# One-hot matrices of an attention loop built on GpSimd instead of VectorE, with the index scatters around it redistributed

## The chip, the cores and the metric

One NeuronCore of one Trainium2 chip runs the kernel. The metric is device time in microseconds (us), the median of three executions of the kernel before. Engines: PE is TensorE (PEld its weight loads), DVE is VectorE, ACT is ScalarE, POOL is GpSimd, SP is the engine that only issues transfers.

## What is computed

A graph of 3125 nodes with 256 features goes through four pairs of a graph layer and a feed-forward layer, with a residual after each. The graph has 53125 directed edges (`src`, `dst`), and the last layer has 32768 edges of its own. Cut to what the change touches:

```python
# second graph layer: a transformer over edges, 8 heads of 32
scores = einsum(Q[dst], K[src]) * SCALE
w = exp(scores - attn_max[dst]); attn_sum = zeros.at[dst].add(w)
out = zeros.at[dst].add(V[src] * w)      # att1; divided by attn_sum afterwards
out = layernorm(residual + out @ Wo + b) # out1
out = layernorm(out + gelu(out @ w1) @ w2)   # net1, ln1b
# third graph layer (weighted sum by src): sum2, head2; its feed-forward: route2, net2, ln2b
# last feed-forward layer: a GAT gate over 32768 edges, grouped by dst (needs the by_dst3 table)
```

## The kernel before, in words

Nodes lie on 125 partitions in 25 tiles. The kernel is a chain of stages; each `Stage` has buffers and semaphores of its own and ends with a barrier of all engines, so a stage lasts as long as the engine that ends last in it. Inside a stage each engine runs its own program in order, and the engines meet at semaphores.

**Edge tables.** Sums over edges need the edges ordered by node. The tables `by_dst`, `by_src` and `by_dst3` (for the last layer) hold chunks of 128 edges of one node tile, with a record of four numbers per edge, among them the index of the other node, the lane within the tile and a weight. For `by_src` and `by_dst3` GpSimd writes the records one by one to their places in DRAM: `scatter` (L238) issues one indirect transfer (L247) per 128 edges, 416 for `by_src` and 256 for `by_dst3`, with a wait for older ones every 16. They are hung as side work (`side=`) onto stages of other work, as the lists `SRC_AT` and `DST3_AT` (L2813, L2814) say, and a stage with side work waits at its end until its scatters have landed. When all are written, the stage `collect` (L2965) loads both tables into SBUF, `by_src` from SP and `by_dst3` from ACT. `by_src` is first needed by sum2, `by_dst3` by the GAT gate near the end.

**att1** (`softmax_sum`, L1234) is the sum over edges with softmax weights, 440 chunks in 110 steps of four. A step: VectorE makes four one-hot matrices, edge by lane (`one_hot`, L598, recorded as L601), by comparing an iota row with each edge's lane and multiplying with its weight; TensorE transposes them (L694); ScalarE copies the result (L1284); TensorE multiplies it with the per-node maxima (L1422); VectorE subtracts these from the scores (L1343); ScalarE exponentiates (L1289); VectorE multiplies the value rows with the weights (L1370), which SP has loaded from DRAM (L1315); TensorE multiplies one-hots and messages (L1430); VectorE adds the result to the node sums (L1390). The one-hots are made three steps ahead, into four buffers: those of step k wait for the records staged by ScalarE (`staged`) and for the matrix products of step k-4 (`summed[3]`). In VectorE's program of a step the argument and the four one-hots come first, then four times an addition and a multiplication. Before the loop VectorE clears the sums, and then makes the one-hots of three steps. GpSimd has only side work in att1: the last 166 scatters of `by_src` and the first 210 of `by_dst3`. The other 46 of `by_dst3` stand beside net1. The GAT stage att3 uses the same function without side work.

**The other stages named here.** out1 and head2 are `turn_project` (a projection tile by tile with a norm at its end); net1 and net2 are `network` (dense feed-forward, one and two experts, bound to TensorE); ln1b and ln2b are `gamma_norm` (L2006), which on SP first loads the scale and shift vectors and the weights of its tail (`end.sync`) and later stores its table five tiles at a time (`end.store`). GpSimd does nothing in head2, net2, ln1b and ln2b.

The lines that set the order in att1:

```python
                for k in range(3):
                    for u in range(BATCH):
                        make(Step(0, k), u)          # VectorE, L1397
                ...
                for u in range(BATCH):               # body(st), L1378
                    for part in arguing[u:u + 1]:
                        part()
                    if third is not None:
                        make(third, u)
```

Of the kernel before, what the change touches and what calls it, by code (L numbers as in the profile page):

```python
# [25 lines left out]
P = 125  # L26
# [5 lines left out]
FIELDS = 4  # L32
# [204 lines left out]

def scatter(nc, table, first, count):  # L238

    def program(pool):
        for n in range(first, first + count):
            turn, flight = n // (FLIGHTS * FLIGHT), n // FLIGHT % FLIGHTS
            if n % FLIGHT == 0 and turn > 0:
                pool.wait_ge(table.sent[flight], 16 * FLIGHT * turn)
            pool.indirect_dma_start(table.sorted_d, bass.IndirectOffsetOnAxis(ap=table.row[:, n:n + 1], axis=0),  # L247
                                    table.records[:, n * FIELDS:(n + 1) * FIELDS], None).then_inc(table.sent[flight], 16)
        for flight in range(FLIGHTS):
            issued = sum(n // FLIGHT % FLIGHTS == flight for n in range(first + count))  # L250
            if issued:
                pool.wait_ge(table.sent[flight], 16 * issued)
    return program


def scatters(nc, s, side):
# [6 lines left out]
    return program  # L263


def collect(nc, name, tables):
    transfer(nc, name, [(t.rec[:], t.by_lane()) for t in tables])

# [322 lines left out]
def one_hots(nc, c, out, rec_s, step):  # L591

    for u in range(BATCH):
        ins = one_hot(nc, c, out, rec_s, step, u)
    return ins


def one_hot(nc, c, out, rec_s, step, u):  # L598

    k = u * FIELDS  # L600
    return nc.vector.tensor_scalar(out[step.slot][:, u * 128:u * 128 + P], c["iota"][:, 0:P],  # L601
                                   rec_s[step.slot][:, k + 1:k + 2], rec_s[step.slot][:, k + 2:k + 3],
                                   ALU.is_equal, ALU.mult)
# [629 lines left out]

def softmax_sum(nc, c, name, heads, hd, rec, blk, chunks, acc, per_node, pn, sorted_rows, scores, stored, leaky, side=()):  # L1234

# [9 lines left out]
    with Stage(nc, name) as s:  # L1245
# [23 lines left out]

        program = scatters(nc, s, side)  # L1270
        with s.block() as block:
# [31 lines left out]

            if side:
                @block.gpsimd
                def _(pool):
                    program(pool)

# [10 lines left out]
            def _(dve):  # L1319
                for sem in (onehots, args, *msgs, *added):  # L1320
                    dve.sem_inc(sem, SLOTS)
                nc.vector.memset(acc[:], 0.0).then_inc(zeroed, 1)
                dve.wait_ge(zeroed, 1)

                def make(st, u):
                    if u == 0:
                        dve.wait_ge(staged, 2 * st.k + 2)
                        dve.wait_ge(summed[BATCH - 1], done(st, SLOTS))
                    ins = one_hot(nc, c, oh, rec_s, st, u)
                    if u == BATCH - 1:  # L1330
                        ins.then_inc(onehots, 1)
# [43 lines left out]
                def body(st):  # L1375
                    later, third = st.ahead(1, steps), st.ahead(3, steps)
                    arguing = argue(later) if later is not None else []
                    for u in range(BATCH):  # L1378
                        for part in arguing[u:u + 1]:
                            part()  # L1380
                        if third is not None:
                            make(third, u)
                    tiles = tiles_of(nc, dve, mybir.EngineType.DVE, blk, st)
                    after = st.ahead(1, steps)
                    for u, b in enumerate(tiles):
                        dve.wait_ge(summed[u], done(st))
                        if u > 0:
                            dve.wait_ge(added[u - 1], done(st))
                        to = acc[:, bass.ds(b * wide, wide)]
                        nc.vector.tensor_tensor(to, to, ps_a[:, u * 512:u * 512 + wide], ALU.add).then_inc(added[u], 1)  # L1390
                        if after is not None:
                            if u == 0:
                                ready(after)
                            multiply(after, u)
                    dve.wait_ge(added[BATCH - 1], done(st))

                for k in range(3):  # L1397
                    for u in range(BATCH):
                        make(Step(0, k), u)
# [605 lines left out]

def gamma_norm(nc, c, name, y, gamma, beta, x, tail, side=()):  # L2006

# [3 lines left out]
    with Stage(nc, name) as s:  # L2011
# [6 lines left out]
        end = Tail(nc, c, s, **tail)  # L2018
        program = scatters(nc, s, side)
        with s.block() as block:  # L2020
            @block.sync
            def _(sp):
                sp.dma_start(gb[:, 0:D], gamma.partition_broadcast(P)).then_inc(loaded, 16)
                sp.dma_start(gb[:, D:2 * D], beta.partition_broadcast(P)).then_inc(loaded, 16)
                end.sync(sp)
                end.store(sp)

            if side:
                @block.gpsimd
                def _(pool):  # L2030
                    program(pool)

# [780 lines left out]
SRC_AT = (55, 85, 225, 235, 250)  # L2813
DST3_AT = 210  # L2814


def model(nc, I, out, probes=None):
# [10 lines left out]
    with Stage(nc, "model") as m:  # L2828
# [40 lines left out]
        with Stage(nc, "graph") as g:  # L2869
# [57 lines left out]
            with Stage(nc, "l1g") as s:  # L2927
                y = s.sb("y", [P, T * D])
                attended = s.sb("attended", [P, T * (D + heads)])
                with Stage(nc, "l1e") as s1:  # L2930
# [14 lines left out]
                    softmax_sum(nc, c, "att1", heads, hd, rec_d, blk_d, CH0, attended, best, heads, v_sorted, scores, None, False,  # L2945
                                [(by_src, SRC_AT[4], C0 - SRC_AT[4]), (by_dst3, 0, DST3_AT)])
                with Stage(nc, "l1p") as s1:
# [8 lines left out]
                    def normalise(V, t, buf):  # L2956
# [6 lines left out]
                    network(nc, c, "net1", af, 1, 512, ACT.Gelu, I["L1_gnn_ffn_w1"], I["L1_gnn_ffn_b1"], I["L1_gnn_ffn_w2"],  # L2963
                            I["L1_gnn_ffn_b2"], c["ones"], y, side=[(by_dst3, DST3_AT, C3 - DST3_AT)])
                collect(nc, "collect", [by_src, by_dst3])  # L2965
                gamma_norm(nc, c, "ln1b", y, I["L1_gnn_ln2_g"], I["L1_gnn_ln2_b"], x,
                           tail=dict(src=x, dst=y, table=y_d, weights=chunks_of(I["L1_ffn_Wg"]), row=I["L1_ffn_bg"], wide=8,
                                     finish=copy_logits(8)))

# [10 lines left out]
            with Stage(nc, "l2") as s:  # L2980
                yf = s.sb("yf", [128, DC * N])
                y = s.sb("y", [P, T * D])
                with Stage(nc, "l2g") as s2:
# [6 lines left out]
                                 columns=I["L2_gnn_b"], mid=(chunks_of(I["L2_gnn_W1"]), I["L2_gnn_b1"]), row=I["L2_gnn_b2"],  # L2990
                                 tail=dict(src=x, dst=y, xt=yf))


                with Stage(nc, "l2f") as s2:
                    scores, picked, gate = s2.sb("scores", [P, 8]), s2.sb("picked", [1, 2], I32), s2.sb("gate", [P, T * 2])
                    global_scores(nc, c, "route2", yf, I["L2_ffn_Wr"], I["L2_ffn_br"], 8, capacity, scores)
                    with Stage(nc, "l2p") as s3:
# [12 lines left out]
                    network(nc, c, "net2", yf, 2, 512, ACT.Gelu, I["L2_ffn_W1"], I["L2_ffn_b1"], I["L2_ffn_W2"], I["L2_ffn_b2"],  # L3010
                            gate, y, picked)

# [5 lines left out]
                           tail=dict(src=x, dst=y, xt=yf, weights=chunks_of(I["L3_gnn_W1"]), wide=128,  # L3018
                                     finish=scaled(acc1, 128, inv3), out=acc1, out_table=z1_d))
                segment_sum(nc, c, "sum3a", z1_d, 128, rec_d, blk_d, CH0, acc1, False, clear=False)  # L3020
# [194 lines left out]
```

## Time and profile before

| | us |
|---|---|
| median of 3 runs | 7467.6 (7465.4 to 7475.17) |
| the profiled execution, its own time | 7495.89 |
| its span in the profile | 7493.4 |
| PE, DVE, POOL, ACT busy | 5078.4, 4033.3, 3452.5, 1338.8 |
| mean granted clock of TensorE | 0.753 of full |

The profile is one execution: start and duration of each instruction, and what it waited for. "xN" counts instructions, "idle before" is the time in which the engine stood still ahead of them, with the instruction that ended the wait behind the arrow. "issue" is time in which it waited for nothing that the profile shows, and a "q" behind an engine's name is its sequencer. Durations of neighbours on VectorE overlap by some 0.08 us, so start-to-start times are what a step is made of. The profile has hardly any chain of waits that tells more than the last few microseconds, so stages are read one at a time.

### The profile page before, as it was taken

To read this page: it belongs to the slowest core of one execution; us is meant where nothing else is said; L and a number is where in the kernel's file an instruction comes from. 1 tells how busy PE (TensorE), PEld (TensorE's weight loads), DVE (VectorE), ACT (ScalarE), POOL (GpSimd) and SP (SyncE) were. 2 spreads that over 40 slices of the span, in tenths; PEclk is the share of its full clock that TensorE was granted. 3 is DMA by queue.
4 is the path that set the end of the run, shared out by engine and by line. 5 is a ranking of instruction groups with operands and counts; after the bars stand their busy time and mean duration, and the time that the engine had idled before them with its cause. 6 is when DMAs were issued, how large, how long until landed. Compare 5 with 4: busy or idle time off the path is not lost. (4 is left out here: it accounts for less than half of the span.)

```text
span 7493.4 us, 102368 instructions
## 1 busy us (share of the span) xinstructions
PE 5078.4 (68%) x23864; PEld 3722.8 (50%) x23865; DVE 4033.3 (54%) x12932; ACT 1338.8 (18%) x4519; POOL 3452.5 (46%) x3971
## 2 busy tenths in 40 slices
PE   5774557876888789776994557764443337568965
PEld 3113335555666677455883335453333334347954
DVE  7895553147999999433105554244443331566632
ACT  0000002133333222122221003120010001232111
POOL 3726771116666577211116773017756770571013
PEclk6896778998999999577997777775555555675577
DMA  0003332326666444003553332001121110100045
GB/s 28 2 4 89 104 104 49 120 74 195 212 213 211 141 128 128 21 14 117 192 176 109 105 104 47 11 19 52 52 42 28 26 26 14 14 8 2 0 133 175
DMA packets 326956, 616.47 MB, mean 82 GB/s; under 512 B 93790, under 2 KB 211387, under 8 KB 316560
## 3 DMA queue, kind: packets, MB, share of 16 engines
q0 software_dynamic: 149360, 314.71, 16.0%
q1 hardware_dynamic: 177036, 299.40, 11.9%
q8 instruction: 61, 1.00, 0.1%
q14 instruction: 95, 0.78, 0.0%
q10 hardware_dynamic: 404, 0.59, 0.0%
HBM read 505.74 MB, written 108.70 MB: 82 GB/s over the span
## 5 line engine op out<-in xcount | busy, mean ns | idle before, releaser
L685 PE MATMUL sum_ps<-sum_rows,sum_oh 128*125 128x257 f32 (+1 forms) x1760 | 636.7, 525 | 524.6 <-DMA sum_rows<-z,sum_idx_s 240.2
L685 PEld LDWEIGHTS sum_ps<-sum_rows,sum_oh 128*125 128x125 f32 x1760 | 431.9, 257 | 728.6 <-issue 452.1
L585 POOL DMA_INDIRECT sum3a_rows<-z,sum3a_idx_s x440 | 418.0, 950 | 590.2 <-ACT sum3a_rec_s L571 457.6
L247 POOL DMA_INDIRECT sorted_by_src<-graph_by_src_records,graph_by_src_row x416 | 438.5, 1054 | 398.9 <-POOLq L61 162.7
L1129 DVE TENSOR_REDUCE scores_top<-scores_ps 125x8 f32<-125x1024 f32 x440 | 534.3, 1216 | 43.1 <-PE scores_ps L1203 22.0
L1017 POOL DMA_INDIRECT scores_rows<-kv,scores_idx_s x440 | 419.4, 953 | 256.0 <-issue 193.1
L585 POOL DMA_INDIRECT sum3b_rows<-z2t,sum3b_idx_s x440 | 417.0, 948 | 189.7 <-issue 117.4
L585 POOL DMA_INDIRECT sum_rows<-z,sum_idx_s x440 | 417.4, 949 | 157.2 <-issue 129.1
L585 POOL DMA_INDIRECT sum_rows<-y,sum_idx_s x440 | 418.0, 950 | 145.2 <-issue 126.1
L685 PE MATMUL sum3a_ps<-sum3a_rows,sum3a_oh 128*125 128x128 f32 x880 | 225.9, 437 | 343.3 <-DMA sum3a_rows<-z,sum3a_idx_s 321.2
L685 PE MATMUL sum3b_ps<-sum3b_rows,sum3b_oh 128*125 128x64 f32 x880 | 211.6, 421 | 354.4 <-DMA sum3b_rows<-z2t,sum3b_idx_s 266.3
L1199 PE MATMUL scores_ps<-scores_far,scores_away 128*125 128x512 bf16 x880 | 349.0, 397 | 140.0 <-DVE scores_top L1129 138.2
L685 PEld LDWEIGHTS sum3a_ps<-sum3a_rows,sum3a_oh 128*125 128x125 f32 x880 | 195.0, 326 | 374.1 <-issue 326.9
L685 PEld LDWEIGHTS sum3b_ps<-sum3b_rows,sum3b_oh 128*125 128x125 f32 x880 | 193.0, 326 | 373.0 <-issue 179.5
L1430 PE MATMUL att_ps_a<-att_msg,att_oh 128*125 128x264 f32 (+1 forms) x1440 | 372.3, 405 | 4.1 <-DVE att_msg L1370 4.1
L1203 PEld LDWEIGHTS scores_ps<-scores_turned,scores_select 128*125 128x125 bf16 x3520 | 337.1, 139 | 70.9 <-issue 1.9
L1203 PE MATMUL scores_ps<-scores_turned,scores_select 128*125 128x128 bf16 x3520 | 349.4, 222 | 0.0
L247 POOL DMA_INDIRECT sorted_by_dst<-model_by_dst_records,model_by_dst_row x256 | 253.6, 991 | 197.8 <-issue 197.8
L2371 POOL MEMSET disp_upto<- 125x125 f32 x3 | 0.6, 203 | 705.3 <-ACTq L2368 705.3
L1430 PEld LDWEIGHTS att_ps_a<-att_msg,att_oh 128*125 128x125 f32 x1440 | 292.4, 251 | 34.3 <-issue 4.4
L665 DVE TENSOR_TENSOR l2g_acc<-l2g_acc,sum_ps 125x256 f32 x440 | 184.8, 420 | 227.6 <-PE sum_ps L685 179.9
L812 POOL DMA_INDIRECT max_rows<-gat,max_idx_s x280 | 264.2, 944 | 91.0 <-issue 78.4
(642 smaller groups left out, 11723.1 us busy)
## 6 DMA issues: line engine op xcount, KB each, us to landing
net1r_w<-in_L_ffn_W SPq DMA_DIRECT2D x64, 1024.0 KB
v_sorted<-scores_rows SPq DMA_DIRECT2D x110, 512.0 KB, 4.6
att_rows<-v_sorted SPq DMA_DIRECT2D x110, 512.0 KB
net_w<-in_L_ffn_W SPq DMA_DIRECT2D x60, 512.0 KB
net_w<-in_L_ffn_w SPq DMA_DIRECT2D x16, 1024.0 KB
out<-net1r_y SPq DMA_DIRECT2D x32, 256.0 KB, 6.4
out<-net_y SPq DMA_DIRECT2D x28, 256.0 KB, 4.0
sum_rows<-y,sum_idx_s POOLq DMA_INDIRECT x440
```

The costliest lines, as they stand in the source:

```text
L247: pool.indirect_dma_start(table.sorted_d, bass.IndirectOffsetOnAxis(ap=table.row[:, n:n + 1], axis=0), table.records[:, n * FIELDS:(n + 1) ...
L585: pool.indirect_dma_start(rows[st.slot][:].rearrange("p (u f) -> p u f", u=BATCH)[:, u, 0:width], None, table, bass.IndirectOffsetOnAxis(a ...
L665: nc.vector.tensor_tensor(to, to, ps[st.slot % 2][:, u * 512:u * 512 + wide], ALU.add).then_inc(added if last else adds, 1)
L685: ins = nc.tensor.matmul(ps[st.slot % 2][:, u * 512:u * 512 + wide], oh[st.slot][:, u * 128:u * 128 + P], rows[st.slot][:, u * wide:(u + 1 ...
L812: pool.indirect_dma_start(rows[st.slot][:, u * stride:(u + 1) * stride], None, table, bass.IndirectOffsetOnAxis(ap=idx_s[st.slot][:, u:u + ...
L1017: pool.indirect_dma_start(rows[st.slot][:].rearrange("p (u f) -> p u f", u=BATCH)[:, u, :], None, kv_table, bass.IndirectOffsetOnAxis(ap=i ...
L1129: V.tensor_reduce(top[st.slot % 2][:, u * heads:(u + 1) * heads], ps[u % 2][:].rearrange("p (h e) -> p h e", e=EC), AX.X, ALU.max).then_in ...
L1199: nc.tensor.matmul(ps[u % 2][:, bank * 512:(bank + 1) * 512], away[st.slot][:, u * 128:u * 128 + P], far[:], start=True, stop=False, skip_ ...
L1203: ins = nc.tensor.matmul(ps[u % 2][:, h * EC:(h + 1) * EC], select[:, at:at + P], turned[st.slot % 2][:], start=False, stop=h % 4 == 3, sk ...
L1430: nc.tensor.matmul(ps_a[:, u * 512:u * 512 + wide], oh[st.slot][:, u * 128:u * 128 + P], msg[st.slot][:, u * wide:(u + 1) * wide], start=T ...
L2371: nc.gpsimd.memset(upto[:], 1.0).then_inc(made, 1)
```

## The change

The transformer's softmax loop has its one-hots made by GpSimd: `softmax_sum` now takes one side part, and its GpSimd program makes the four one-hots of a step, then issues one or two scatters from the fifth step on, spread evenly over the rest. The semaphore `onehots` is now counted by GpSimd. att1 keeps 166 scatters of `by_src` and loses all of `by_dst3`. Those stand beside net1 (60), head2 (80) and net2 (116). The collect stage is gone: ln1b fetches `by_src` and ln2b `by_dst3`, on SP between `end.sync` and `end.store`. att3 has no side part and keeps its one-hots on VectorE.

```diff
+def scatter_one(nc, pool, table, n):
+    turn, flight = n // (FLIGHTS * FLIGHT), n // FLIGHT % FLIGHTS
+    if n % FLIGHT == 0 and turn > 0:
+        pool.wait_ge(table.sent[flight], 16 * FLIGHT * turn)
+    pool.indirect_dma_start(table.sorted_d, bass.IndirectOffsetOnAxis(ap=table.row[:, n:n + 1], axis=0),
+                            table.records[:, n * FIELDS:(n + 1) * FIELDS], None).then_inc(table.sent[flight], 16)
+def scatter_end(pool, table, upto):
+    for flight in range(FLIGHTS):
+        issued = sum(n // FLIGHT % FLIGHTS == flight for n in range(upto))
+        if issued:
+            pool.wait_ge(table.sent[flight], 16 * issued)
...
@@ softmax_sum
-            if side:
+            if side is not None:
                 @block.gpsimd
                 def _(pool):
-                    program(pool)
+                    pool.sem_inc(onehots, SLOTS)
+                    table, first, count = side
+                    sent = 0
+                    for k in range(steps):
+                        st = Step(k // SLOTS, k % SLOTS)
+                        pool.wait_ge(staged, 2 * st.k + 2)
+                        pool.sem_inc(go, 1)
+                        pool.wait_ge(summed[BATCH - 1], done(st, SLOTS))
+                        pool.sem_inc(go, 1)
+                        for u in range(BATCH):
+                            ins = one_hot(nc.gpsimd, c, oh, rec_s, st, u)
+                        ins.then_inc(onehots, 1)
+                        while k >= 4 and sent < count and sent * (steps - 4) < count * (k - 3):
+                            scatter_one(nc, pool, table, first + sent)
+                            sent += 1
+                    scatter_end(pool, table, first + count)
...
-                for sem in (onehots, args, *msgs, *added):
+                for sem in (args, *msgs, *added):
                     dve.sem_inc(sem, SLOTS)
+                if not hosted:
+                    dve.sem_inc(onehots, SLOTS)
...
-                        if third is not None:
+                        if third is not None and not hosted:
                             make(third, u)
...
-                for k in range(3):
+                for k in range(0 if hosted else 3):
...
@@ gamma_norm
                 end.sync(sp)
+                sp.dma_start(fetch.rec[:], fetch.by_lane()).then_inc(fetched, 16)
                 end.store(sp)
+                sp.wait_ge(fetched, 16)
...
-DST3_AT = 210
+DST3_AT = (60, 140)
...
@@ model: att1, net1, collect, ln1b
-                                [(by_src, SRC_AT[4], C0 - SRC_AT[4]), (by_dst3, 0, DST3_AT)])
+                                (by_src, SRC_AT[4], C0 - SRC_AT[4]))
-                            I["L1_gnn_ffn_b2"], c["ones"], y, side=[(by_dst3, DST3_AT, C3 - DST3_AT)])
-                collect(nc, "collect", [by_src, by_dst3])
+                            I["L1_gnn_ffn_b2"], c["ones"], y, side=[(by_dst3, 0, DST3_AT[0])])
...
+                                     finish=copy_logits(8)), fetch=by_src)
@@ model: head2, net2, ln2b
+                                 tail=dict(src=x, dst=y, xt=yf), side=[(by_dst3, DST3_AT[0], DST3_AT[1] - DST3_AT[0])])
+                            gate, y, picked, side=[(by_dst3, DST3_AT[1], C3 - DST3_AT[1])])
+                                     finish=scaled(acc1, 128, inv3), out=acc1, out_table=z1_d), fetch=by_dst3)
```

## Rows read from the trace of the kernel before

**Rows 1.** Groups by line, loop of att1: count, busy us, mean ns, idle before and its releaser
```profile
L1430 PE MATMUL att_ps_a<-att_msg,att_oh 128*125 128x264 f32 x880 | 243.1, 423 | 3.0 <-DVE att_msg L1370 3.0
...
L694 PE MATMUL att_ps_t<-model_ident,att_oh 128*125 128x128 f32 x428 | 75.9, 302 | 38.6 <-DVE att_oh L601 38.4
...
L1390 DVE TENSOR_TENSOR l1g_attended<-l1g_attended,att_ps_a 125x264 f32 x440 | 184.9, 420 | 1.1 <-DVE l1g_attended L1390 0.6 <-issue 0.2
L1370 DVE TENSOR_TENSOR att_msg<-att_rows,att_msg 128x256 f32<-128x256 f32 x440 | 182.8, 416 | 6.7 <-ACT att_msg L1289 6.7
L601 DVE TENSOR_SCALAR att_oh<-model_iota,att_rec_s 128x125 f32<-128x125 f32 x428 | 121.5, 359 | 1.6
...
L247 POOL DMA_INDIRECT sorted_by_dst<-model_by_dst_records,model_by_dst_row x195 | 195.2, 1001 | 62.7 <-issue 62.7
L247 POOL DMA_INDIRECT sorted_by_src<-graph_by_src_records,graph_by_src_row x151 | 152.2, 1008 | 46.0 <-issue 45.7 <-DMA sorted_by_src<-graph_by_src_records,graph_by_src_row 0.3
```

**Rows 2.** Timeline of VectorE, one step of att1: start us, us, engine, line, operation
```profile
2726.74 0.19 DVE L1343 TENSOR_TENSOR att_arg<-l1e_scores,att_ps_n 128x32 f32<-128x32 f32 x1
2726.94 1.11 DVE L601 TENSOR_SCALAR att_oh<-model_iota,att_rec_s 128x125 f32<-128x125 f32 x4
2727.97 0.42 DVE L1390 TENSOR_TENSOR l1g_attended<-l1g_attended,att_ps_a 125x264 f32 x1
...
2730.76 0.19 DVE L1343 TENSOR_TENSOR att_arg<-l1e_scores,att_ps_n 128x32 f32<-128x32 f32 x1
```

**Rows 3.** Timeline, end of att1 and first work of the next stage
```profile
3026.07 0.43 DVE L1390 TENSOR_TENSOR l1g_attended<-l1g_attended,att_ps_a 125x264 f32 x1 [0.21 <-DVE l1g_attended L1390]
...
3044.60 0.96 POOL L247 DMA_INDIRECT sorted_by_dst<-model_by_dst_records,model_by_dst_row  x1 [0.30 <-issue]
...
3053.22 0.36 DVE L2953 TENSOR_SCALAR l1p_inv<-l1g_attended 125x200 f32<-125x200 f32 x1 [26.73 <-PEq L61]
```

**Rows 4.** Timeline, start of att1
```profile
2551.69 1.03 POOL L247 DMA_INDIRECT sorted_by_src<-graph_by_src_records,graph_by_src_row  x1 [14.51 <-POOLq L61]
...
2560.18 1.22 PE L694 MATMUL att_ps_t<-model_ident,att_oh 128*125 128x128 f32 x4 [12.09 <-DVE att_oh L601]
...
2570.95 1.43 DVE L1370 TENSOR_TENSOR att_msg<-att_rows,att_msg 128x256 f32<-128x256 f32 x4 [6.70 <-ACT att_msg L1289]
```

**Rows 5.** Timeline of GpSimd, in the first stage and in the score stage
```profile
1.64 0.36 POOL L171 TENSOR_SCALAR_AFFINE_SELECT model_ident<-model_ident 128x128 f32<-128x128 f32 x1
1.97 0.42 POOL L174 TENSOR_SCALAR_AFFINE_SELECT kit_tri_f<-kit_tri_f 128x128 f32<-128x128 f32 x1
...
2255.45 0.24 POOL L1007 TENSOR_TENSOR scores_parts<-scores_rest,scores_parts 128x32 bf16<-128x32 f32 x1 [0.18 <-POOL scores_parts L1004]
2256.51 0.97 POOL L1017 DMA_INDIRECT scores_rows<-kv,scores_idx_s  x1 [0.82 <-issue]
```

**Rows 6.** Timeline, net1 to ln1b over the collect stage, and net2 to ln2b
```profile
3319.57 2.05 DVE L2312 SCALAR_TENSOR_TENSOR l1g_y<-net_ps_y,model_ones,l1g_y 125x256 f32 x5 [15.00 <-PE net_ps_y L2280]
...
3329.28 0.06 DVE L2051 MEMSET ln1b_eps<- 125x1 f32 x1 [7.65 <-PEq L61]
...
4951.90 2.05 DVE L2312 SCALAR_TENSOR_TENSOR l_y<-net_ps_y,l2f_gate,l_y 125x256 f32 x5 [15.00 <-PE net_ps_y L2280]
...
4955.08 0.06 DVE L2051 MEMSET ln2b_eps<- 125x1 f32 x1 [1.13 <-PEq L61]
```

**Rows 7.** Groups by line in out1 and net1, then the timeline: net1, head2, route2, net2
```profile
L247 POOL DMA_INDIRECT sorted_by_dst<-model_by_dst_records,model_by_dst_row x46 | 44.0, 957 | 130.5 <-issue 130.5
...
3161.37 0.35 SPq L2204 DMA_DIRECT2D net_b<-in_L_gnn_ffn_b  x1
...
4586.91 0.36 SPq L1752 DMA_DIRECT2D head_col<-in_L_gnn_b  x1
...
4681.42 6.66 DVE L2756 TENSOR_REDUCE route_tot<-l_yf 128x2 f32<-128x6250 f32 x1 [4.51 <-PEq L61]
...
4707.38 0.35 SPq L2204 DMA_DIRECT2D net_b<-in_L_ffn_b  x1
```

More of the change, by code:

```diff
@@ L243, in program @@
         for n in range(first, first + count):
[L244 to L252, printed above, removed]
+            scatter_one(nc, pool, table, n)
+        scatter_end(pool, table, first + count)
     return program
@@ L263, in scatters @@
     return program
-def collect(nc, name, tables):
-    transfer(nc, name, [(t.rec[:], t.by_lane()) for t in tables])
 class Places:
@@ L593, in one_hots, with one_hot @@
     for u in range(BATCH):
-        ins = one_hot(nc, c, out, rec_s, step, u)
+        ins = one_hot(nc.vector, c, out, rec_s, step, u)
     return ins
-def one_hot(nc, c, out, rec_s, step, u):
+def one_hot(engine, c, out, rec_s, step, u):
     k = u * FIELDS
-    return nc.vector.tensor_scalar(out[step.slot][:, u * 128:u * 128 + P], c["iota"][:, 0:P],
+    return engine.tensor_scalar(out[step.slot][:, u * 128:u * 128 + P], c["iota"][:, 0:P],
                                    rec_s[step.slot][:, k + 1:k + 2], rec_s[step.slot][:, k + 2:k + 3],
@@ L1231, in _, with softmax_sum @@
                 edge_steps(pe, steps, body)
-def softmax_sum(nc, c, name, heads, hd, rec, blk, chunks, acc, per_node, pn, sorted_rows, scores, stored, leaky, side=()):
+def softmax_sum(nc, c, name, heads, hd, rec, blk, chunks, acc, per_node, pn, sorted_rows, scores, stored, leaky, side=None):
     vw = heads * hd
@@ L1268, in weights @@
             return msg[st.slot][:].rearrange("p (u f) -> p u f", u=BATCH)[:, :, vw:wide]
-        program = scatters(nc, s, side)
+        hosted = side is not None
         with s.block() as block:
@@ L1302, in _ @@
                 edge_steps(act, steps, body)
-            if side:
+            if side is not None:
                 @block.gpsimd
                 def _(pool):
-                    program(pool)
+                    pool.sem_inc(onehots, SLOTS)
[13 more added lines that the diff above has]
+                            sent += 1
+                    scatter_end(pool, table, first + count)
             if sorted_rows is not None:
@@ L1328, in make @@
                         dve.wait_ge(summed[BATCH - 1], done(st, SLOTS))
-                    ins = one_hot(nc, c, oh, rec_s, st, u)
+                    ins = one_hot(nc.vector, c, oh, rec_s, st, u)
                     if u == BATCH - 1:
@@ L2003, in _, with gamma_norm @@
                         end.vector(dve, i)
-def gamma_norm(nc, c, name, y, gamma, beta, x, tail, side=()):
+def gamma_norm(nc, c, name, y, gamma, beta, x, tail, fetch):
     with Stage(nc, name) as s:
@@ L2018, in gamma_norm @@
         end = Tail(nc, c, s, **tail)
-        program = scatters(nc, s, side)
+        fetched = s.sem("fetched")
         with s.block() as block:
@@ L2025, in _ @@
                 end.sync(sp)
+                sp.dma_start(fetch.rec[:], fetch.by_lane()).then_inc(fetched, 16)
                 end.store(sp)
[L2028 to L2031, printed above, removed]
+                sp.wait_ge(fetched, 16)
             @block.scalar
@@ L2990, in model @@
                                  columns=I["L2_gnn_b"], mid=(chunks_of(I["L2_gnn_W1"]), I["L2_gnn_b1"]), row=I["L2_gnn_b2"],
-                                 tail=dict(src=x, dst=y, xt=yf))
+                                 tail=dict(src=x, dst=y, xt=yf), side=[(by_dst3, DST3_AT[0], DST3_AT[1] - DST3_AT[0])])
                 with Stage(nc, "l2f") as s2:
@@ L3010, in model @@
                     network(nc, c, "net2", yf, 2, 512, ACT.Gelu, I["L2_ffn_W1"], I["L2_ffn_b1"], I["L2_ffn_W2"], I["L2_ffn_b2"],
-                            gate, y, picked)
+                            gate, y, picked, side=[(by_dst3, DST3_AT[1], C3 - DST3_AT[1])])
                 x1f, x2f = s.sb("x1f", [128, N]), s.sb("x2f", [64, N])
@@ L3018, in model @@
                            tail=dict(src=x, dst=y, xt=yf, weights=chunks_of(I["L3_gnn_W1"]), wide=128,
-                                     finish=scaled(acc1, 128, inv3), out=acc1, out_table=z1_d))
+                                     finish=scaled(acc1, 128, inv3), out=acc1, out_table=z1_d), fetch=by_dst3)
                 segment_sum(nc, c, "sum3a", z1_d, 128, rec_d, blk_d, CH0, acc1, False, clear=False)
```

1 line of the change is left out of this document (removed).

## The prediction, made before the changed kernel was run

> **What bounds the kernel now.** The work runs stage after stage on one core, so I read only the stages that the diff touches: first the groups by line over the loop of the transformer's softmax stage (att1), then the timeline of one of its steps and of both its ends, then the stage ends around the collect stage, then the stages that are to take scatters.
>
> att1 makes 110 steps. The first message is made at 2570.95 [rows 4] and VectorE's last addition ends at 3026.07 + 0.43 = 3026.50 [rows 3]: 455.6 us, 4.14 us per step. VectorE sets this pace. Its four groups hold 184.9 + 182.8 + 121.5 us and the small argument, and it hardly ever waits: 1.1, 6.7 and 1.6 us of idle time [rows 1]. A step of VectorE has the argument, four one-hots that take 2727.97 - 2726.94 = 1.03 us from start to start, and four pairs of addition and multiplication [rows 2]. TensorE is close behind: before its transposes of the one-hots (L694) it waits 38.4 us in all for the one-hots of L601 [rows 1], 0.35 us per step. If these came at once its step would be 4.14 - 0.35 = 3.79 us; the other 3.79 is its own work, at whatever clock it was granted.
>
> GpSimd issues 376 scatters in att1. It is late: its last one is issued at 3044.60, and the next stage starts at 3053.22, 26.7 us after VectorE was done [rows 3]. So att1 has two bounds, VectorE in the loop and GpSimd at the end.
>
> **The change part by part, against the profiled execution (7495.9 us, 28.3 above the median of 7467.6; I carry the differences over to the median).**
>
> 1. End of att1. 210 of the 376 scatters leave; the last of the 166 others is issued before the last step's messages, so GpSimd is done first. What is left is an ordinary change of stage, 1.13 us from net2 to ln2b [rows 6]. Gain 26.72 - 1.13 = **25.6 us**. Next in line to be late is VectorE's last addition, as it must be.
>
> 2. Start of att1. TensorE's first transpose waits until 2560.18 for VectorE, which first clears the sums; GpSimd is free at 2551.69 [rows 4] and needs 4 x 0.36 = 1.4 us (below), so the chain of transposes, copies and node rows begins near 2553.3, 6.9 us earlier. It is a chain of waits of one step each and moves as a whole. I take **6.5 us**; 0 if the first rows' transfers are what is late next, which the trace of before hides.
>
> 3. The loop. VectorE loses 1.03 us per step and could go at 3.11. TensorE could go at 3.79. GpSimd now has, per step: four one-hots, and 166 / 106 = 1.57 scatters. A scatter costs (152.2 + 46.0) / 151 = 1.31 us in att1 [rows 1] and 0.957 + 0.30 = 1.26 in net1, where nothing else runs on VectorE for long [rows 7]; the difference may be the one-hots of VectorE that now leave, so I take 1.30: 2.04 us. No one-hot of GpSimd is in the trace. The nearest row is a select over 128 x 128 f32, which also compares and writes one value per element: 1.97 - 1.64 = 0.33 us from start to start [rows 5]. I take 0.36, for the two scalar operands; ends 0.20 (less than the select, one pass without comparing) and 0.66 (two passes of the select). Going from computing to a scatter costs up to 0.82 - 0.30 = 0.52 us more than from scatter to scatter (score stage, [rows 5] and the 0.30 of [rows 3]), though some of that is waits and address arithmetic which is not needed here: 0.25, ends 0 and 0.52. For collisions with VectorE I add 0.25 per step, ends 0 and 1.7 (rival C). Sum: 4 x 0.36 + 0.25 + 2.04 + 0.25 = **3.98 us**. So GpSimd becomes the bound, just above TensorE's 3.79: 107 steps x (4.14 - 3.98) = **17 us** gained. The ends of this term: 37 us gained (TensorE's 3.79 holds whatever GpSimd does), and, with all costs at their upper ends together (6.9 us per step), nearly 300 us lost, which I leave outside the range.
> The new waits on GpSimd are for the staged records and for the sums of four steps before; behind them stand only scatters that nobody in att1 waits for. Those who wait for the one-hots are TensorE's transposes and ScalarE's staging four steps on.
>
> A rule speaks against this part. The trace shows scatters of 1.008 us beside VectorE's one-hots and of 0.957 without [rows 1, 7], so the two engines do disturb each other a little. The Trainium skill (SBUF — State Buffer, "Who interferes with whom") says that GpSimd and VectorE share one pair of ports under an exclusive lock, and that a VectorE instruction with two inputs in SBUF shuts out a GpSimd instruction that reads SBUF until it ends. The multiplication of L1370 has two such inputs. What that would do is rival C.
>
> 4. net1 gets 60 scatters for 46: 60 x 1.26 = 76 us, in a stage from 3161.37 to 3321.62 [rows 6, 7]. Nothing; the cover is TensorE's 160 us.
>
> 5. head2 gets 80 scatters. It starts at 4586.91 and route2's first work is at 4681.42 [rows 7]: 94.5 us. GpSimd starts some 0.7 us in and needs 80 x 1.26 = 100.8, so its last scatter is generated at 4587.6 + 100.8 - 0.3 = 4688.1, and from there the landing and the change of stage take 3053.22 - (3044.60 + 0.96) = 7.7 us [rows 3]: 4695.8. **Loss 14 us** (13 to 16). What was an idle engine becomes the last one.
>
> 6. net2 gets 116 scatters: 146 us between 4707.38 and 4953.95 [rows 6, 7]. Nothing, with 100 us of cover.
>
> 7. The collect stage goes. From the end of net1's last work, 3321.62, to ln1b's first is 7.65 us; from net2 to ln2b 1.13 [rows 6]. Gain **6.5 us**. The two fetches now stand on SP in ln1b and ln2b, each behind the loads of the stage's own weights and ahead of the stores of its table, whose first waits for five normalised tiles anyway. 0 us; if the loads did suffer from it, 2 or 3 us.
>
> Sum: -25.6 - 6.5 - 17 + 14 - 6.5 = **-41.6 us**: 7454 for the profiled execution, **7426** for the median.
>
> **Rivals** (a measurement of this kernel can tell about 0.2%, 15 us). Without the loop the parts give -24.6.
>
> A. *Cheap one-hots.* If GpSimd's step stays below 3.87 or so, TensorE's 3.79 decides: 107 x 0.35 = 37 us, total -62, **7406**. For it: the select's spacing of 0.33 includes its fixed cost. Against it: two operations, two scalars read per partition. 0.22.
>
> B. *GpSimd slower than VectorE was.* At 4.30 per step, with a one-hot of 0.44, the loop loses 17 us and the ends win 25: total -7, **7460**, no change that can be measured. It holds between 4.23 and 4.51 per step. 0.15.
>
> C. *The two engines shut each other out* (slower). Place: the four one-hots of a step against its four multiplications, 0.42 us each [rows 1], which fill about 40% of a step. If every second one-hot waits out a whole multiplication, GpSimd's step is 3.73 + 4 x 0.21 = 4.57: 107 x 0.43 = 46 us lost, total +21, **7489**. It decides from 4.51 per step on, that is from 0.20 us of waiting per one-hot; I took 0.06. Were it VectorE that waited a whole one-hot before each multiplication, its step would be 3.11 + 4 x 0.36 = 4.55, nearly the same. For it: both engines are then busy most of the time. Against it: the disturbance seen in [rows 1, 7] is only 0.05 us per scatter. 0.14.
>
> The forecast itself has GpSimd between 3.87 and 4.23 per step: 0.49.
>
> **How the numbers follow.** Faster by over 0.2% are the forecast and A: 0.71. Within 0.2% is B: 0.15. Slower is C: 0.14. The range goes from 7402, a little beyond A (start of att1 at its full 6.9, head2 at 13), to 7478, which takes in B and the cheaper half of what lies between B and C; outside are some 0.05 below and 0.13 above.
>
> **What would show it.** In the profile after: one-hots on POOL, 440 of them, mean start-to-start near 0.36 (step 3; A below 0.33, C shown by spacings that come in two sizes); att1's loop near 3.98 per step, TensorE still waiting for the one-hots, now from POOL, 0.2 us per step (A: no waits there; C: more than now); VectorE idle for about a quarter of the loop; VectorE's last addition followed by the next stage after about 1.1 us (step 1); in head2 route2's first work 108.9 us behind the stage's start instead of 94.5, with GpSimd the last engine (step 5); ln1b's first work 1.1 us behind net1's last (step 7). The prediction is wrong if the loop is outside 3.79 to 4.23, or if head2 is no longer than before.

## The result and the profile after

| | before | after |
|---|---|---|
| median, us | 7471.39 (4 runs) | 7573.71 (4 runs, 7561.79 to 7592.29) |
| ratio | | 1.0134, interval 1.0103 to 1.0165 |
| the profiled execution | 7495.89 | 7580.78 |

The change makes the kernel 102 us slower. The forecast was 7426, with a range up to 7478: wrong in sign.

The groups by line over att1's loop after (the window from the first message to the last addition), the same view as [rows 1]. Line numbers have moved: L605 is the one-hot, L698 its transpose, L1451 the product with the messages, L1391 the multiplication, L1411 the addition, L243 the scatter.

```profile
L605 POOL TENSOR_SCALAR att_oh<-model_iota,att_rec_s 128x125 f32<-128x125 f32 x424 | 344.3, 819 | 12.8 <-PE att_ps_a L1451 8.0
L1451 PE MATMUL att_ps_a<-att_msg,att_oh 128*125 128x264 f32 x880 | 296.6, 493 | 2.8 <-DVE att_msg L1391 2.8
L1391 DVE TENSOR_TENSOR att_msg<-att_rows,att_msg 128x256 f32<-128x256 f32 x439 | 195.9, 447 | 0.0
L1411 DVE TENSOR_TENSOR l1g_attended<-l1g_attended,att_ps_a 125x264 f32 x439 | 186.1, 424 | 67.0 <-PE att_ps_a L1451 56.4 <-DVE l1g_attended L1411 0.4 <-issue 0.4
L243 POOL DMA_INDIRECT sorted_by_src<-graph_by_src_records,graph_by_src_row x166 | 172.9, 1041 | 36.1 <-issue 35.8 <-PE att_ps_a L1451 0.3
...
L698 PE MATMUL att_ps_t<-model_ident,att_oh 128*125 128x128 f32 x428 | 85.0, 330 | 85.8 <-POOL att_oh L605 85.7
...
L1364 DVE TENSOR_TENSOR att_arg<-l1e_scores,att_ps_n 128x32 f32<-128x32 f32 x109 | 20.5, 188 | 155.2 <-PE att_ps_n L1443 150.9 <-issue 4.2
```

Read GpSimd's two rows first: 344.3 + 12.8 + 172.9 + 36.1 = 566.1 of the window's 573.0 us. GpSimd is never idle but for 12.8 us and the 0.22 us ahead of each scatter, so it sets the pace. The mean price of one of its one-hots is **0.82 us**; the forecast had 0.36, plus 0.06 for collisions. Then see who waits: TensorE 85.7 us before the transposes, for GpSimd (38.4 before, for VectorE), and VectorE, which hardly waited before, 155.2 + 67.0 us. One stretch of GpSimd's timeline, and of TensorE's:

```profile
2718.81 1.07 POOL L243 DMA_INDIRECT sorted_by_src<-graph_by_src_records,graph_by_src_row  x1 [0.17 <-issue]
2719.93 3.14 POOL L605 TENSOR_SCALAR att_oh<-model_iota,att_rec_s 128x125 f32<-128x125 f32 x4
2723.24 1.07 POOL L243 DMA_INDIRECT sorted_by_src<-graph_by_src_records,graph_by_src_row  x1 [0.17 <-issue]
2724.61 1.11 POOL L243 DMA_INDIRECT sorted_by_src<-graph_by_src_records,graph_by_src_row  x1 [0.30 <-issue]
2725.76 3.14 POOL L605 TENSOR_SCALAR att_oh<-model_iota,att_rec_s 128x125 f32<-128x125 f32 x4
2729.07 1.07 POOL L243 DMA_INDIRECT sorted_by_src<-graph_by_src_records,graph_by_src_row  x1 [0.17 <-issue]
...
2728.96 0.70 PE L698 MATMUL att_ps_t<-model_ident,att_oh 128*125 128x128 f32 x4 [1.58 <-POOL att_oh L605]
```

Four one-hots take 3.14 us at one stretch, 0.79 each; the mean of 0.82 has some longer ones in it. Between the groups stand one or two scatters. The first scatter behind a group has 0.17 us of idle time, less than the 0.30 from scatter to scatter: the change from computing to a transfer costs nothing. TensorE's transposes begin 0.06 us after the fourth one-hot's end (2725.76 + 3.14 = 2728.90).

The start and the end of att1 and the change from net1 to ln1b, against [rows 4], [rows 3] and [rows 6]:

```profile
2552.59 12.44 POOL L605 TENSOR_SCALAR att_oh<-model_iota,att_rec_s 128x125 f32<-128x125 f32 x16 [14.49 <-PEq L1431]
2555.80 1.22 PE L698 MATMUL att_ps_t<-model_ident,att_oh 128*125 128x128 f32 x4 [7.25 <-POOL att_oh L605]
2566.57 1.43 DVE L1391 TENSOR_TENSOR att_msg<-att_rows,att_msg 128x256 f32<-128x256 f32 x4 [6.64 <-ACT att_msg L1293]
...
3140.18 0.43 DVE L1411 TENSOR_TENSOR l1g_attended<-l1g_attended,att_ps_a 125x264 f32 x1 [0.21 <-DVE l1g_attended L1411]
3141.72 0.36 DVE L2971 TENSOR_SCALAR l1p_inv<-l1g_attended 125x200 f32<-125x200 f32 x1 [1.10 <-PEq L61]
...
3407.86 2.05 DVE L2330 SCALAR_TENSOR_TENSOR l1g_y<-net_ps_y,model_ones,l1g_y 125x256 f32 x5 [15.00 <-PE net_ps_y L2298]
3410.74 0.06 DVE L2069 MEMSET ln1b_eps<- 125x1 f32 x1 [0.84 <-PEq L61]
3412.58 0.33 SPq L2047 DMA_DIRECT2D graph_by_src_rec<-sorted_by_src  x1
```

The loop lasts 3140.18 + 0.43 - 2566.57 = 574.0 us, 5.22 per step against 4.14. The next stage follows its last addition after 1.1 us, where it had taken 26.7, and ln1b follows net1 after 0.84, where it had taken 7.65. In head2 route2's first work comes at 4777.0, 110.7 us after the stage's start at 4666.3, behind the landing of the 80 scatters:

```profile
4666.28 0.36 SPq L1773 DMA_DIRECT2D head_col<-in_L_gnn_b  x1
...
4767.09 0.96 POOL L243 DMA_INDIRECT sorted_by_dst<-model_by_dst_records,model_by_dst_row  x1 [0.30 <-issue]
4776.97 6.66 DVE L2774 TENSOR_REDUCE route_tot<-l_yf 128x2 f32<-128x6250 f32 x1 [25.53 <-PEq L61]
```

Where the time went, in the two profiled executions: loop 574.0 - 455.6 = +118.4, start of att1 -4.8 (the first message comes 4.4 us earlier, in a stage that began 0.5 later), its end -25.6, collect -6.8 (0.84 - 7.65), head2 +16.2 (110.7 - 94.5). That makes +97.4, and +97.9 with the later start. The first work of ln2b, where the last part of the change sits, comes 95.4 us later, 2.5 less; 2.1 of these lie between ln1b's first work and head2's start. The spans differ by 85.6 only: the stages behind took 9.8 us less in this execution. The one profiled before (7495.89) stood 24.5 us above the median of the table, this one 7, and those 17.4 us lie between the 85 of the profiles and the 102 of the medians.

### The profile page after: what moved, and what is told of

It reads as the page before. It is cut to its first block and busy times, and to the rows that moved or that the text cites. A ratio compares the mean times of both kernels' runs of the same rounds, so it can differ in the third digit from the quotient of the medians.

```text
span 7579.0 us, 102407 instructions
## 1 busy us (share of the span) xinstructions
PE 5139.5 (68%) x23864; PEld 3776.6 (50%) x23865; DVE 3948.6 (52%) x12492; ACT 1339.0 (18%) x4519; POOL 3807.6 (50%) x4411
## 3 DMA queue, kind: packets, MB, share of 16 engines
q0 software_dynamic: 149360, 314.71, 15.9%
## 5 line engine op out<-in xcount | busy, mean ns | idle before, releaser
L243 POOL DMA_INDIRECT sorted_by_src<-graph_by_src_records,graph_by_src_row x416 | 443.6, 1066 | 371.7 <-POOLq L61 148.2
L1451 PE MATMUL att_ps_a<-att_msg,att_oh 128*125 128x264 f32 (+1 forms) x1440 | 426.0, 448 | 4.0 <-DVE att_msg L1391 4.0
L605 POOL TENSOR_SCALAR att_oh<-model_iota,att_rec_s 128x125 f32<-128x125 f32 x440 | 356.7, 818 | 27.3 <-PEq L1431 14.5
L243 POOL DMA_INDIRECT sorted_by_dst<-model_by_dst_records,model_by_dst_row x256 | 245.5, 959 | 247.0 <-POOLq L61 169.9
L1451 PEld LDWEIGHTS att_ps_a<-att_msg,att_oh 128*125 128x125 f32 x1440 | 324.8, 274 | 47.3 <-issue 4.4
```

The source lines that it names most:

```text
L605: return engine.tensor_scalar(out[step.slot][:, u * 128:u * 128 + P], c["iota"][:, 0:P], rec_s[step.slot][:, k + 1:k + 2], rec_s[step.slot ...
L1451: nc.tensor.matmul(ps_a[:, u * 512:u * 512 + wide], oh[st.slot][:, u * 128:u * 128 + P], msg[st.slot][:, u * wide:(u + 1) * wide], start=T ...
```

## The experiments

Theory 1, from the profile after: **the price of GpSimd's comparing instruction** is the whole miss; TensorE and VectorE wait behind it. Rivals: 2, **the shared port** (rival C of the forecast: the multiplications of VectorE hold GpSimd up), and 3, **waits between the engines and TensorE's clock**: its granted clock in the loop is 0.81 where it was 0.91 to 0.97, so slower products might hold back everyone.

**e1: one-hots back on VectorE, the rest of the change kept.**

```diff
-        hosted = side is not None
+        hosted = False
# and GpSimd's program is the 166 scatters alone
```

> The changed kernel with one edit undone: att1's one-hots are made by VectorE again, GpSimd has only the 166 scatters there. Theory 1 (the price of GpSimd's one-hots is the whole loss, the moves are worth what the two traces show): att1's loop back at 4.14 us per step, next stage 1.1 us behind VectorE's last addition, head2 16 us longer, collect gone (7 us); against the kernel before: -25.6 - 7 + 16 = -17 us, about 7455. Rival (the moved scatters or the fetches cost something of their own that the two traces hide): no better than 7471, or slower. The stage's earlier start (6.5 us) is lost again in both.

Measured: 7456.41 (12 runs; before, in these comparisons, 7471.72, 17 runs), ratio 0.9979, interval 0.9970 to 0.9987. The one-hots cost 7573.71 - 7456.41 = 117 us by themselves, and the moved scatters and fetches gain 15, as step by step above: -25.6 - 6.8 + 16.2 = -16.2.

**e2: as e1, with the scatters of by_dst3 where a dense stage covers them all.**

```diff
-DST3_AT = (60, 140)
+DST3_AT = (110, 110)
```

> As the run with the one-hots on VectorE, and the by_dst3 scatters placed as 110 beside net1, none beside head2, 146 beside net2. Theory 1 (head2 is longer only because 80 scatters of 1.26 us outlast it): head2 back to 94.5 us, net1 (110 x 1.26 = 139 of its 160 us) and net2 (146 x 1.26 = 184 of 247) unchanged; against the kernel before -25.6 - 7 = -33 us, about 7439. Rival (any scatters beside a projection or a network slow it): net1 and net2 become longer by more than 3 us each, and the gain is under 20 us.

Measured: 7435.52 (5 runs), ratio 0.9950, interval 0.9937 to 0.9963. Head2 takes 88.7 us where it took 110.6 in e1. That is also below the 94.5 of before; TensorE's granted clock in it is 0.95, and was 0.88. Net1 hides 110 scatters and net2 146: the times from their first transfer to the norm behind them are 160.2 and 248.1 us, 160.6 and 247.0 in e1.

**e3: the changed kernel, all 166 scatters behind the last one-hots.**

```diff
-                        while k >= 4 and sent < count and sent * (steps - 4) < count * (k - 3):
+                        while k == steps - 1 and sent < count:
```

> The changed kernel, but all 166 scatters stand behind the last step's one-hots, so that in the loop GpSimd makes only one-hots. Theory 1 (GpSimd's load adds up: 4 one-hots of 0.78 to 0.80 us and 1.51 scatters): a step of GpSimd is 3.1 to 3.3 us, below TensorE's 3.79, and the loop runs at about 3.8 to 3.9 us per step instead of 5.22; behind it come 166 x 1.26 = 209 us of scatters, so the kernel is about 60 us longer than the changed one. Rival 2 (the two engines shut each other out at the shared port, one-hots against multiplications): the loop stays above 4.5. Rival 3 (the chain of waits from sums to one-hots to transposes sets the pace): above 4.5 too, with GpSimd waiting.

One run, 7607.21. The groups by line, from the first message to the last addition:

```profile
L605 POOL TENSOR_SCALAR att_oh<-model_iota,att_rec_s 128x125 f32<-128x125 f32 x424 | 346.1, 828 | 46.5 <-PE att_ps_a L1451 43.1 <-ACT att_rec_s L575 3.3
L1451 PE MATMUL att_ps_a<-att_msg,att_oh 128*125 128x264 f32 x880 | 226.8, 401 | 2.8 <-DVE att_msg L1391 2.8
...
L698 PE MATMUL att_ps_t<-model_ident,att_oh 128*125 128x128 f32 x428 | 74.6, 297 | 3.4 <-POOL att_oh L605 2.5
```

A one-hot costs the same 0.83 us, but without scatters GpSimd needs 3.3 us per step and now waits for TensorE (43.1 us), which waits for it 2.5 us in all. The loop runs from 2565.7 to 2967.6, 3.65 us per step, with TensorE's clock at 0.99: TensorE is busy for 391.5 of the 402 us, so this is close to its own floor. The four one-hots and the four multiplications of a step are all still there. So neither they together nor the clock keep the loop from being fast; the sum of one-hots and scatters on GpSimd does. (The 166 scatters then stand alone at the end, 208 us, from the last addition to the next stage at 3175.5. The kernel is 33.5 us longer than the changed one, not the 60 expected: the loop had been put at 3.8 to 3.9 us per step.)

**e4: the disputed price by itself.** A small stage in front, in which GpSimd makes eight instructions of each form alone and then eight one-hots beside sixteen instructions of VectorE; in att1 the one-hots are VectorE's, as in e1.

> The kernel with one-hots on VectorE, plus a small stage in front in which GpSimd runs eight instructions each of several forms over iota, with VectorE standing still: the one-hot as it is (125 wide, two scalars read per partition), 32 wide, comparison only, immediates instead of scalars, multiply and add, bf16 output, a two-input product, a copy; then eight one-hots alone and eight beside VectorE products with two SBUF inputs, beside sums with a PSUM input, and beside f32 scalar products. Theory 1: the one-hot takes 0.78 us alone, and beside VectorE at most 0.05 more. What makes it 0.78 and not the select's 0.33: if the two scalars read per partition, immediates bring it under 0.45; if the second operation or the comparison, the comparison only or multiply and add do; if it is work per element, 32 columns take 0.3 or less. Rival 2 (exclusive port): beside the two-input products one-hots of 0.78 + 0.3 or more, or products of well over 0.42.

One run, 7532.69. GpSimd's timeline there (start, us for all eight), then VectorE's:

```profile
35.86 6.26 POOL L232 TENSOR_SCALAR probe_hot<-model_iota,model_ones 128x125 f32<-128x125 f32 x8 [32.77 <-DVE probe_ps L260]
42.11 3.61 POOL L234 TENSOR_SCALAR probe_hot<-model_iota,model_ones 128x32 f32<-128x32 f32 x8
45.70 4.62 POOL L236 TENSOR_SCALAR probe_eq<-model_iota 128x125 f32<-128x125 f32 x8
50.39 5.59 POOL L238 TENSOR_SCALAR probe_imm<-model_iota 128x125 f32<-128x125 f32 x8
56.07 3.46 POOL L240 TENSOR_SCALAR probe_muladd<-model_iota,model_ones 128x125 f32<-128x125 f32 x8
...
68.92 1.91 POOL L246 COPY probe_copy<-model_iota 128x125 f32<-128x125 f32 x8
70.83 6.21 POOL L252 TENSOR_SCALAR probe_by_none<-model_iota,model_ones 128x125 f32<-128x125 f32 x8
84.29 11.34 POOL L252 TENSOR_SCALAR probe_by_two<-model_iota,model_ones 128x125 f32<-128x125 f32 x8 [7.25 <-DVE probe_d_scalar_alone L271]
95.78 6.20 POOL L252 TENSOR_SCALAR probe_by_psum<-model_iota,model_ones 128x125 f32<-128x125 f32 x8 [0.15 <-DVEq L279]
102.14 7.52 POOL L252 TENSOR_SCALAR probe_by_scalar<-model_iota,model_ones 128x125 f32<-128x125 f32 x8 [0.16 <-DVEq L282]
...
77.15 2.77 DVE L267 TENSOR_TENSOR probe_d_two_alone<-probe_a,probe_b 128x256 f32<-128x256 f32 x8 [41.40 <-POOL probe_by_none L252]
...
82.49 1.70 DVE L271 TENSOR_SCALAR probe_d_scalar_alone<-probe_a 128x256 f32<-128x256 f32 x8
84.10 5.45 DVE L267 TENSOR_TENSOR probe_d_two<-probe_a,probe_b 128x256 f32<-128x256 f32 x16
...
102.14 3.85 DVE L271 TENSOR_SCALAR probe_d_scalar<-probe_a 128x256 f32<-128x256 f32 x16 [0.98 <-POOL probe_by_psum L252]
```

The eight beside the products by their durations, shortest, median and longest in ns:

```profile
L252 POOL TENSOR_SCALAR probe_by_two<-model_iota,model_ones x8: 787/787/5927, 84.3 to 94.8; 128x125 f32<-128x125 f32 x8
```

A one-hot costs 6.26 / 8 = 0.78 us with nothing beside it. It is the comparison that costs: the comparison alone 0.58, multiplication and addition with the same two scalars per partition 0.43, a copy 0.24; immediates in place of the scalars save 0.08. A form 32 wide still costs 0.45, so 0.33 us of the 0.78 are the 93 further elements. At that rate all 125 would make 0.44 us, and some 0.34 are paid per instruction (an estimate from these two widths).

The shared port is real too, and the expectation of at most 0.05 us more beside VectorE was wrong. Beside products of two SBUF inputs, issued back to back, the eight one-hots took 11.34 us, 5.1 more than alone. The sixteen products kept their spacing (5.45 / 16 = 0.34 us; alone 2.77 / 8 = 0.35). The first one-hot bore all of it: it lasted 5.93 us, to 0.67 us behind the end of VectorE's row of products, and the other seven 0.79 each. Beside additions that read PSUM the eight took 6.20, as alone. Beside f32 multiplications by a constant, with one SBUF input, they took 7.52, 1.3 more; VectorE's sixteen took 0.24 us each, 0.21 alone.

By the rule of the Trainium skill (SBUF — State Buffer, "Who interferes with whom"), a VectorE instruction with two SBUF inputs contends with GpSimd's reads, and one with at most one SBUF input does not, unless it runs in a mode that uses both ports. The rows of the products and of the additions agree. The multiplications by a constant did contend; they would have to be in such a mode, which no view here shows. Of the modes with two ports the same section says that whoever issues first has the pair for its whole instruction. Here GpSimd did not get its turn between one two-input product and the next.

**e8: another form of the same size.** The changed kernel with two multiplications (identity times weight times weight) in place of the comparison and the multiplication, on GpSimd: the one-hots hold other values.

```diff
-                            ins = one_hot(nc.gpsimd, c, oh, rec_s, st, u)
+                            ins = cheap_one_hot(nc.gpsimd, c, oh, rec_s, st, u)
# and in cheap_one_hot, with the output as in one_hot:
+    return engine.tensor_scalar(out[step.slot][:, u * 128:u * 128 + P], c["ident"][:, 0:P],
+                                rec_s[step.slot][:, k + 2:k + 3], rec_s[step.slot][:, k + 2:k + 3], ALU.mult, ALU.mult)
```

> The changed kernel, with GpSimd's instruction of the softmax loop doing two multiplications instead of a comparison and a multiplication, over the same 125 elements (identity times weight times weight): the output is another, the amount and order of the work the same. Alone such an instruction took 0.44 us and the comparing one 0.78. Theory (the price of the comparison is the whole miss): a one-hot 0.48 us, GpSimd 4 x 0.48 + 1.94 = 3.87 us per step instead of 5.22, 145 us less than the changed kernel: 7420 to 7435, as forecast blind. Rival 'waits between the engines or the shared port make the miss': the loop stays above 4.5 us per step, above 7490.

Measured: 7436.29 (4 runs), ratio 0.9944, interval 0.9923 to 0.9965: 137 us less than the changed kernel. In the loop the instruction costs 0.505 us, a little over the 0.48 expected, and the loop goes at 4.04 us per step, not 3.87. (e4 had timed a multiplication and an addition, not this pair.)

```profile
L613 POOL TENSOR_SCALAR att_oh<-model_ident,att_rec_s 128x125 f32<-128x125 f32 x424 | 211.0, 505 | 16.5 <-PE att_ps_a L1458 11.6
L1398 DVE TENSOR_TENSOR att_msg<-att_rows,att_msg 128x256 f32<-128x256 f32 x440 | 203.8, 464 | 5.6 <-ACT att_msg L1300 5.6
```

**e7: a third price.** The changed kernel again, over iota and the edge's lane, with `None, ALU.is_equal`: the comparison alone, the edge's weight left out.

> The changed kernel, with the edge weight left out of GpSimd's one-hots (comparison alone, 0.59 us alone). A third price between the two. Theory: 0.59 + 0.04 = 0.63 us per one-hot, 4 x 0.63 + 1.94 = 4.46 us per step, 7485 to 7495. Rival: as in e8, no change in proportion, loop at 4.8 us or more.

One run, 7480.69; a one-hot costs 632 ns in the loop. The loops together:

| kernel | us per one-hot of GpSimd | loop, us | us per step |
|---|---|---|---|
| e8 | 0.505 | 3014.0 - 2569.5 = 444.5 | 4.04 |
| e7 | 0.632 | 3054.7 - 2564.4 = 490.3 | 4.46 |
| after | 0.819 | 574.0 | 5.22 |

From e7 to after four one-hots cost 4 x 0.187 = 0.75 us more, and the step is 0.76 longer: all of the price comes through. From e8 to e7 4 x 0.127 = 0.51 gives 0.42: in e8 the scatters took 1.07 us each, 1.03 in e7, and GpSimd waited 16.5 us in all, 12.8 in e7. The forecast had 0.36 per one-hot and 0.50 per step for the switch and for collisions, 0.485 per one-hot in all. With 0.505 in its place (e8) the kernel comes to 7436, near the forecast's 7426.

**e5 and e6: the one-hots divided.** GpSimd makes one (e5) or two (e6) of a step's four, VectorE the others, with a semaphore for each engine; scatters as in e2.

```diff
+        mine = 2 if side is not None else 0
...
-                        for u in range(BATCH):
-                            ins = one_hot(nc.gpsimd, c, oh, rec_s, st, u)
-                        ins.then_inc(onehots, 1)
+                        for u in range(mine):
+                            ins = one_hot(nc.gpsimd, c, oh, rec_s, st, u)
+                        ins.then_inc(onehots_p, 1)
...
-                        if third is not None and not hosted:
+                        if third is not None and u >= mine:
...
+                        pe.sem_inc(go, 1)
+                        pe.wait_ge(onehots_p, done(st))
# and ScalarE waits for both before it stages new records
```

> GpSimd makes one of a step's four one-hots, VectorE the other three; GAT scatters 110 beside net1, none in head2, 146 beside net2, so the kernel to compare with is e2 (7435.5). Theory (GpSimd's one-hot is worth 0.82 us, its scatters 1.94 us per step, VectorE's one-hot 0.26 us): GpSimd 0.82 + 1.94 = 2.8 us per step, VectorE 3.11 + 0.78 = 3.9, TensorE 3.65 to 3.8. VectorE still sets the pace, 3.9 to 4.0 us per step against e2's 4.16: -17 to -28, 7408 to 7419. Rival 'any one-hot of GpSimd beside VectorE slows both (shared port)': VectorE's step lengthens by as much as it saves, 7430 or more.

> As e5, with two of the four one-hots on GpSimd. Theory: GpSimd 2 x 0.82 + 1.94 = 3.6 us per step, VectorE 3.11 + 0.52 = 3.63, TensorE 3.65 to 3.8: the loop goes at 3.7 to 3.85 us per step, all three engines close together, 33 to 50 us less than e2: 7385 to 7402, faster than both kernels by over 60 us. Rival 'shared port': 4.0 us per step or more, 7420 or more.

Measured: e5 7405.26 (6 runs, 7402.12 to 7430.13), ratio 0.9908, interval 0.9891 to 0.9925; **e6 7402.41** (4 runs, 7399.85 to 7403.25), ratio 0.9900, interval 0.9879 to 0.9920. Both beat both kernels: e6 by 70 us and 171 us. Between the two the medians differ by 3 us, less than e5's own runs do. The groups of e6 over its loop, and its window:

```profile
L1396 DVE TENSOR_TENSOR att_msg<-att_rows,att_msg 128x256 f32<-128x256 f32 x440 | 190.3, 433 | 6.8 <-ACT att_msg L1298 6.7
L605 POOL TENSOR_SCALAR att_oh<-model_iota,att_rec_s 128x125 f32<-128x125 f32 x212 | 186.2, 882 | 30.6 <-PE att_ps_a L1459 24.3 <-ACT att_rec_s L575 2.0
...
L698 PE MATMUL att_ps_t<-model_ident,att_oh 128*125 128x128 f32 x432 | 73.9, 294 | 15.9 <-DVE att_oh L605 12.5 <-issue 0.8
```

```profile
core 0: us, PE busy (x) PEld busy (x) DVE busy (x) ACT busy (x) POOL busy (x), PEclk, DMA share, GB/s
2572.00:2995.00 423.00, 396.08 (x2172) 312.23 (x2172) 398.35 (x1203) 106.06 (x322) 357.44 (x378) 0.99 0.41 132
```

The loop (2571.7 to 2994.9) goes at 3.85 us per step. TensorE and VectorE are busy for 396 and 398 us of 423, 94%, and TensorE stands still only 15.9 us before the transposes, 12.5 of them for one-hots. e5's loop goes at 3.90 (429.3 us), so the second one-hot that moves saves 0.05, not VectorE's 0.26: TensorE's 3.65 (e3) is close by then. (The profiled execution of e5 was the slowest of its six; its surplus lies behind ln2b, which it reaches 2.7 us after e6.) No run here tells how the last 0.2 us between 3.85 and 3.65 divides among the engines.

## Why the prediction was wrong

**Step 3, the loop: the step that failed.** "I take 0.36, for the two scalar operands; ends 0.20 (less than the select, one pass without comparing) and 0.66 (two passes of the select)." A one-hot costs GpSimd 0.78 alone and 0.82 in the loop, outside both ends. The row it was taken from, the select of [rows 5], also compares and writes one value per element, but is another instruction; what counts on GpSimd is the form. With the measured price the forecast's own sum gives 4 x 0.82 + 2.04 = 5.3 us per step against 5.22 measured; the other terms were right or too careful (scatters 1.04 + 0.22 = 1.26 for 1.30 each, the switch 0 for 0.25). The guess that VectorE's one-hots made the scatters of att1 longer is not borne out: with those one-hots gone from att1 they took 1.04. The rest of the miss is arithmetic: the loop at +118 instead of -17. The sum of all upper ends, 6.9 us per step, was named and left outside the range. But the one-hot at its own upper end, with every other term as taken, already gives 4 x 0.66 + 0.25 + 2.04 + 0.25 = 5.18 us per step, 111 us lost in the loop and some 7554 in all. The range, which ends at 7478, leaves out an end of its main term.

**Step 3's rivals.** C had the right sign and not the cause. Its mechanism is there (e4), but in the loop of after it is rare. GpSimd's one-hots of att1 in after, shortest, median and longest in ns:

```profile
L605 POOL TENSOR_SCALAR att_oh<-model_iota,att_rec_s x440: 782/792/1094, 2552.6 to 3129.0; 128x125 f32<-128x125 f32 x147
```

Of the 440, 382 take less than 0.85 us and only 37 more than 0.95, up to 0.30 over the median, which is nearly the 0.34 of one product. That is the second size of spacing that C named, for one one-hot in twelve where C took every second. On the mean it makes 0.04 us over the 0.78; C needed 0.20. In e5 and e6, where VectorE is busy 94 to 96% of the time and also makes one-hots of its own, it is 0.10 to 0.12. That this surplus is the port is argued: no run took the multiplications away. The additions between the multiplications read PSUM, and e4 shows that these leave GpSimd alone, so the loop has no long row of products; why a single product so seldom holds a one-hot up is not shown. A (TensorE's floor near 3.79) was right in kind: 3.65 at a granted clock of 0.99 in e3.

**The clock** was no cause: GpSimd waited only 12.8 us for anyone, and in e3, e5 and e6, where TensorE's gaps are gone, the same products run at 0.99 to 1.00. The granted clock of the loop is the lower, the longer TensorE waits for one-hots: 0.81 with 85.7 us of waiting in after (products 493 ns), 0.91 with 56.0 in e7, 0.93 with 39.8 in e8, 0.99 with 2.5 in e3 (products 401 ns). The longer products fall into TensorE's gaps and can cost the loop no more than those 12.8 us.

**Step 1**, the end: forecast -25.6, measured -25.6, next stage after 1.10. **Step 2**, the start: -6.5 forecast, -4.8 measured; the first transposes come at 2555.80, not 2553.3, since the first four one-hots take 3.1 us and not 1.4. **Steps 4 and 6**, scatters beside net1 and net2: 0, as forecast; e2 shows 110 and 146 hidden. **Step 5**, head2: +14 forecast, 110.7 against 94.5 measured, +16.2 (forecast 108.9 for the stage); from the end of the last scatter to route2 it is 8.9 us, where 7.7 was taken. **Step 7**, collect: -6.5 forecast, -6.8 measured. The fetch (0.33 us of issuing on SP) does not lengthen ln1b; ln2b is 1.2 us longer than before (0.7 to 1.0 in e1, e2 and e6), which the forecast allowed for with 2 or 3 and took at 0. Apart from the loop the forecast had -24.6, the profile -21.0.

## What to carry to other kernels

Work moved to another engine must be priced with the same instruction on that engine, by a run of its own if the trace has none; a similar one was off by a factor of two, and ends at about half and double of it were too narrow. A range has to hold at least each main term at its own end. Multiply before moving: at four per step, each 0.1 us of error was 44 us. Where two engines are both near the bound, divide the instances between them rather than moving all of them: two of four gained 33 us (e6 against e2), where all four lost 117 (after against e1).

## What the runs showed of the hardware

- GpSimd's instruction with a comparison and a multiplication (128 x 125, f32) costs 0.78 us, multiplication and addition in the same form 0.43, a comparison alone 0.58 (e4); VectorE makes the first every 0.26 us [rows 2].
- Eight such instructions of GpSimd beside sixteen back-to-back products of VectorE: 11.34 us instead of 6.2, all of it in the first, which lasted 5.93; VectorE undisturbed. Beside sixteen f32 multiplications by a constant: 7.52, and VectorE's 0.24 us each instead of 0.21 (e4). In the loop, where single products alternate with additions from PSUM, both give way a little: one-hots take 0.82 to 0.90 in the mean, products 421 to 447 ns where they took 416 (464 in e8).
- A scatter right behind computing on GpSimd has 0.17 us of idle time ahead of it, one behind another scatter 0.30.
